# Attention with the first three query tiles made as rows: their probabilities transposed by DMA, and the normalisation moved from GpSimd to VectorE

**Profiler page.** How to read it: one execution, slowest core, us unless ns; L and a number is a source line. 1 busy time by engine, 2 the same in 40 slices (tenths; PEclk the granted TensorE clock), 3 DMA queues, 4 the chain that set the end, 5 groups by cost and what they waited for, 6 DMA issues and landing times.

```text
span 1250.2 us, 28547 instructions
## 1 busy us (share of the span) xinstructions
PE 1238.9 (99%) x10631; PEld 680.8 (54%) x10631; DVE 952.6 (76%) x2352; ACT 790.6 (63%) x1279; POOL 839.2 (67%) x618
## 2 busy tenths in 40 slices
PE   8999999999999999999999999999999999999999
PEld 5444444444444446666666566666555666666544
DVE  7765788889895668888888888888878888887121
ACT  5664122122230159999998889888888898888600
POOL 2343333333334258999999999999999999999600
PEclk9999999999999999999999999999999999999999
DMA  8669836455733137587764333343694663441241
GB/s 320 185 136 204 203 130 193 135 161 176 204 126 112 44 77 94 70 139 108 107 159 125 119 95 115 124 153 111 145 173 126 149 175 95 112 115 54 86 143 51
DMA packets 198920, 167.15 MB, mean 134 GB/s; under 512 B 100736, under 2 KB 158592, under 8 KB 198784
## 3 DMA queue, kind: packets, MB, share of 16 engines
q1 hardware_dynamic: 182464, 149.60, 48.5%
q10 hardware_dynamic: 16320, 15.73, 4.0%
HBM read 95.68 MB, written 55.71 MB: 121 GB/s over the span
## 4 chain that ended last, share of the span: by engine, by line
PE 92%; SPq 4%; ACT 2%; DMA 1%; DVE 1%; issue 1%; ACTq 0%; DVEq 0%
PE bank L235 10%; PE bank L236 10%; PE bank L237 10%; PE bank L1639 9%; PE bank L890 9%; PE bank L1273 9%; PE bank L1274 9%; PE bank L1275 9%; PE bank L1666 6%; PE bank L1667 3%; SPq L1331 2%; PE bank L680 2%; PE bank L681 2%; PE bank L682 2%; DMA arena<-in_L_attn_wv 1%
## 5 line engine op out<-in xcount | busy, mean ns | idle before, releaser
L1428 POOL TENSOR_TENSOR arena<-arena 128x768 f16<-128x768 f32 x384 | 621.3, 1644 | 36.7 <-ACT arena L1503 32.4
L1503 ACT ACTIVATE arena<-arena 128x768 f16<-128x768 f32 x384 | 322.8, 841 | 9.7
L907 DVE CUSTOM_DVE_ANT_0 bank<-bank,arena 128x128 f32<-128x128 f32 (+3 forms) x512 | 244.7, 497 | 71.0 <-PE bank L890 70.7
L1496 ACT ACTIVATE arena<-bank 128x512 f32<-128x512 f32 x448 | 254.4, 582 | 23.7 <-PE bank L1639 23.7
L235 PE MATMUL bank<-wslot,xnT_h 128*128 128x512 f16 x632 | 239.6, 379 | 1.0 <-DVE arena L1570 1.0
L237 PE MATMUL bank<-wslot,xnT_l 128*128 128x512 f16 x632 | 238.7, 378 | 0.0
L236 PE MATMUL bank<-wslot,xnT_h 128*128 128x512 f16 x632 | 238.5, 377 | 0.0
L1639 PE MATMUL bank<-arena 98*128 98x128 f16 (+3 forms) x1152 | 219.5, 271 | 2.3 <-DMA arena<-arena 2.1
L890 PE MATMUL bank<-arena 96*128 96x512 f16 (+3 forms) x768 | 220.2, 326 | 0.0
L1072 POOL TENSOR_TENSOR arena<-arena 128x512 f32<-128x512 f32 x32 | 50.1, 1566 | 228.1 <-DVE arena L1138 228.0
L1273 PE MATMUL bank<-xnT_h,arena 128*128 128x512 f16 x512 | 194.1, 379 | 0.0
(11 more groups left out here) (129 smaller groups left out, 1602.3 us busy)
## 6 DMA issues: line engine op xcount, KB each, us to landing
arena<-in_L_attn_x SPq DMA_DIRECT2D x34, 256.0 KB, 3.1
arena<-v_scr SPq DMA_DIRECT2D x64, 130.0 KB, 2.5
q_scr<-arena ACTq DMA_DIRECT2D x64, 128.0 KB
w_scr<-arena SPq DMA_DIRECT2D x32, 256.0 KB, 3.1
arena<-q_scr SPq DMA_DIRECT2D x64, 128.0 KB, 2.6
arena<-k_scr SPq DMA_DIRECT2D x64, 128.0 KB, 2.5
wslot<-w_scr SPq DMA_DIRECT2D x16, 512.0 KB, 4.5
y_scr<-arena SPq DMA_DIRECT2D x32, 256.0 KB, 2.1
```

The source lines that it names most:

```text
L1428: nc.gpsimd.tensor_tensor(p_l[:, n % 2, cs], p32[:, cs], p_h[:, n % 2, cs], ALU.subtract).then_inc(s_lop, 1)
L1496: act.activation(p32[:, 512 * u:512 * u + 512], src, ACT.Exp, scale=scales[n % H // HG]).then_inc(s_exp, 1)
L1503: act.activation(p_h[:, n % 2, at:end], p32[:, at:end], ACT.Copy).then_inc(s_hi, 1)
```

**Old kernel.**

| what | value |
|---|---|
| time, median of 3 runs (range) | 1252.22 us (1251.72 to 1252.45) |
| time of the profiled execution | 1252.3 us |
| its span | 1250.2 us |
| PE, PEld busy | 1238.9 us (99%), 680.8 us (54%) |
| DVE busy | 952.6 us (76%) |
| ACT busy | 790.6 us (63%) |
| POOL busy | 839.2 us (67%) |
| chain that ended last | PE 92%, SP queue 4%, ACT 2% |

**Task.**

```python
# x: (2, 1024, 1024) f32, 32 heads of 32
xn = layernorm(x)
q, k, v = (heads(xn @ w) for w in (wq, wk, wv))
q, k = rotary(q), rotary(k)
scores = einsum('bhqd,bhkd->bhqk', q, k) / sqrt(32)
probs = softmax(where(causal, scores, lowest))
o = einsum('bhqk,bhkd->bqhd', probs, v)
out = x + o @ wo + xn @ dequantize(W_q, scale, zero).T
```

**Patch.** Of the 36 blocks, the six that belong to the first three query tiles (`EARLY = 3`) are no longer computed transposed. Their masked scores, which DVE already makes as rows for the maximum, are written to SBUF; DVE makes a bias from their maxima, ACT takes the exponential in three instructions (128, 256 and 384 columns) and casts the 768 columns to f16 behind the next head's first exponential, POOL subtracts for the low half, and two DMA transposes put the halves into `p_h` and `p_l`. The two f16 row buffers are double. 30 transposed blocks in 8 units remain (the last has two blocks); diagonal blocks 3 to 6 are masked in unit 4, block 7 in unit 7. The normalisation moves from POOL to DVE, in halves, with the sum kept in PSUM. The order of PE, ACT, DVE and POOL in a head is changed to match. For the first two heads the rows are made ahead of the loop.

```diff
-BLOCKS = [(0, t) for t in range(1, 8)] + [(6, 7)] + [(1, t) for t in range(2, 6)] + [(2, t) for t in range(3, 7)] + \
-         [(t, t) for t in range(8)] + \
-         [(1, 6), (1, 7), (5, 6), (5, 7)] + [(2, 7), (4, 5), (4, 6), (4, 7)] + [(3, t) for t in range(4, 8)]
-DIAGONAL = (4, 5)
+EARLY = 3
+BLOCKS = [(j, t) for j in range(3) for t in range(3, 7)] + [(3, t) for t in range(4, 8)] + \
+         [(t, t) for t in range(3, 7)] + \
+         [(4, 5), (4, 6), (4, 7), (0, 7)] + [(5, 6), (5, 7), (1, 7), (2, 7)] + [(6, 7), (7, 7)]
+LATE = len(BLOCKS)
+BLOCKS += [(j, t) for t in range(EARLY) for j in range(t + 1)]
+DIAGONAL = 4
-UNITS = len(BLOCKS) // UNIT
+UNITS = -(-LATE // UNIT)
+PW = 6 * P
-HIGHS = 6
+HIGHS = LATE * P // PW
-SEGMENTS_AFTER_UNIT = [(0,), (1,), (2, 3), (4,), (5,), (6, 7), (8,), (9, 10), (11,)]
+LAST_EARLY = 6
+SEGMENTS_AFTER_UNIT = [(0,), (1,), (2, 3), (4,), (5, 6), (7, 8), (9, 10), (11,)]
...
+        row_first = [words(24664, PW), words(25432, PW)]
+        row_h = [words(at, PW // 2).bitcast(F16) for at in (23128, 26200)]
+        row_l = [words(at, PW // 2).bitcast(F16) for at in (23512, 24000)]
...
-            if diagonal:
+            if t < EARLY:
...
+                elif t == 0 and n > 2:
+                    wait(dve, s_row_l, n)
+                at = t * (t + 1) // 2 * P
+                nc.vector.tensor_tensor_reduce(row_scores(n)[:, at:at + w], src, later_keys[:, 512 - w:512], 1.0, -3.0e38,
+                                               ALU.add, ALU.max, dst).then_inc(s_max, 1)
+            elif diagonal:
...
+        def row_scores(n):
+            return row_first[n] if n < 2 else p32[:, LATE * P:]
+
+        def row_bias(dve, n):
+            g = n % H // HG
+            wait(dve, s_max, NSEG * n + LAST_EARLY + 1)
+            wait(dve, s_row_e, EARLY * (n - 1))
+            nc.vector.scalar_tensor_tensor(less_max[:, n % 2], mx[:, n % 2, 0, 0:EARLY], -1.0,
+                                           exp_scale[:, g:g + 1].to_broadcast([P, EARLY]),
+                                           ALU.mult, ALU.mult).then_inc(s_less, 1)
+
+        def row_exp(act, n, t):
+            wait(act, s_less, n + 1)
+            cs = slice(t * (t + 1) // 2 * P, (t + 1) * (t + 2) // 2 * P)
+            act.activation(row_scores(n)[:, cs], row_scores(n)[:, cs], ACT.Exp, bias=less_max[:, n % 2, t:t + 1],
+                           scale=scales[n % H // HG]).then_inc(s_row_e, 1)
+
+        def row_high(act, n):
+            wait(act, s_row_e, EARLY * (n + 1))
+            wait(act, s_row_l, n - 1)
+            wait(act, s_turn_h[n % 2], 16 * (n // 2))
+            act.activation(row_h[n % 2], row_scores(n), ACT.Copy).then_inc(s_row_h, 1)
+
+        def row_low(pool, n):
+            wait(pool, s_row_h, n + 1)
+            wait(pool, s_turn_l[n % 2], 16 * (n // 2))
+            nc.gpsimd.tensor_tensor(row_l[n % 2], row_scores(n), row_h[n % 2], ALU.subtract).then_inc(s_row_l, 1)
...
+                if n == NGRP * CH - 1:
+                    row_low(pool, 0)
+                    row_low(pool, 1)
...
+                    for k in range(2):
+                        for t in range(EARLY):
+                            row_exp(act, k, t)
+                        row_high(act, k)
                     v_high(act, 0)
...
+            def turn_rows(n):
+                cs = slice(LATE * P, len(BLOCKS) * P)
+                wait(sp, s_pv, QT * (n - 2) + EARLY)
+                for ready, src, part, moved in ((s_row_h, row_h, p_h, s_turn_h), (s_row_l, row_l, p_l, s_turn_l)):
+                    wait(sp, ready, n + 1)
+                    sp.dma_start_transpose(part[:, n % 2, cs].rearrange("p (b s) -> p b s", s=P),
+                                           src[n % 2]).then_inc(moved[n % 2], 16)
...
+                if n + 1 < PAIRS:
+                    turn_rows(n + 1)
                 if moved_group(n) is not None and moved_group(n)[0] < BY_PE:
...
                 if n >= 1:
-                    low(n - 1, 2)
+                    low(n - 1, 4)
+                    if n + 1 < PAIRS:
+                        row_low(pool, n + 1)
                 if n >= 3:
                     head_low(n - 3)
-                if n >= 2:
-                    normalise(n - 2)
                 low(n, 0)
                 low(n, 1)
...
+                low(n, 2)
+                low(n, 3)
...
             for n in range(PAIRS):
                 exps(n, 0)
+                if 1 <= n < LAST:
+                    row_high(act, n + 1)
                 exps(n, 1)
                 high(n, 0)
...
                 exps(n, 5)
+                rows(n + 2, 0)
                 if n >= 2:
                     head_high(n - 2)
+                high(n, 3)
+                rows(n + 2, 1)
                 exps(n, 6)
-                high(n, 3)
+                rows(n + 2, 2)
                 exps(n, 7)
-                high(n, 4)
-                exps(n, 8)
...
-                high(n, 5)
+                high(n, 4)
...
-                nc.vector.tensor_reduce(osum[:, n % 2, ts], sums[:, :, 0:2 * HD].rearrange("p t (r d) -> p t d r", r=2),
-                                        AX.X, ALU.add).then_inc(s_c[half], 1)
+                total = turn[half][:, 384:512].rearrange("p (t d) -> p t d", d=HD)
+                nc.vector.reciprocal(rsum[:, n % 2, ts], sums[:, :, 2 * HD]).then_inc(s_sum, 1)
+                nc.vector.tensor_reduce(total, sums[:, :, 0:2 * HD].rearrange("p t (r d) -> p t d r", r=2),
+                                        AX.X, ALU.add).then_inc(s_sum, 1)
+                dve.wait_ge(s_sum, 4 * n + 2 * half + 2)
+                nc.vector.tensor_tensor(o32[:, n % 2, ts], total, rsum[:, n % 2, ts].unsqueeze(2).to_broadcast([P, 4, HD]),
+                                        ALU.mult).then_inc(s_c[half], 1)
...
-                maxima(4, 5)
-                mask(n, 4)
-                maxima(5, 6)
-                mask(n, 5)
-                maxima(6, 9)
+                mask(n)
+                maxima(4, LAST_EARLY + 1)
+                if n + 2 < PAIRS:
+                    row_bias(dve, n + 2)
+                maxima(LAST_EARLY + 1, 9)
                 if n >= 1:
                     sum_parts(n - 1, 0)
-                maxima(9, NSEG)
+                maxima(9, 11)
+                mask_last(n)
+                maxima(11, NSEG)
...
-                        fill(filler, 1)
+                        fill(filler, 2 if u == 4 else 1)
...
-                        for t in {5: (0, 1, 2), 6: (3,), 7: (4, 5), 8: (6, 7)}.get(u, ()):
+                        for t in {3: (0, 1, 2), 5: (3,), 6: (4, 5), 7: (6, 7)}.get(u, ()):
```

More of the change, by code:

```diff
@@ L34 @@
 MASKED = 2.0 ** 60
-BLOCKS = [(0, t) for t in range(1, 8)] + [(6, 7)] + [(1, t) for t in range(2, 6)] + [(2, t) for t in range(3, 7)] + \
-         [(t, t) for t in range(8)] + \
-         [(1, 6), (1, 7), (5, 6), (5, 7)] + [(2, 7), (4, 5), (4, 6), (4, 7)] + [(3, t) for t in range(4, 8)]
-DIAGONAL = (4, 5)
+EARLY = 3
[5 more added lines that the diff above has]
+DIAGONAL = 4
 SLOT = {jt: n for n, jt in enumerate(BLOCKS)}
 UNIT = 4
-UNITS = len(BLOCKS) // UNIT
-CHUNK = 3
-CHUNKS = UNITS // CHUNK
-CW = CHUNK * UNIT * P
-HIGHS = 6
+UNITS = -(-LATE // UNIT)
+PW = 6 * P
+HIGHS = LATE * P // PW
 SEGMENTS = [(t, 0, 512, False) for t in range(4, QT)] + \
@@ L78, in piece_at, with unit_blocks @@
     return 8 + (p - FIRST_T) // 2, p % 2
+def unit_blocks(u):
+    return min(UNIT, LATE - u * UNIT)
 def unit_runs(u):
     runs = []
-    for k in range(UNIT):
+    for k in range(unit_blocks(u)):
         j, t = BLOCKS[u * UNIT + k]
@@ L797, in build @@
         rsum = words(23112, 16).rearrange("p (k t) -> p k t", k=2)
-        osum = words(23640, 512).rearrange("p (k t d) -> p k t d", k=2, t=QT)
         later_keys_T = words(23008, 64).bitcast(BF16)
-        later_keys = words(24152, 256).bitcast(BF16)
+        later_keys = words(24400, 256).bitcast(BF16)
         p32 = words(4096, 4608)
@@ L805, in build @@
         p_l = words(13312, 4608).bitcast(F16).rearrange("p (k n) -> p k n", k=2)
+        row_first = [words(24664, PW), words(25432, PW)]
+        row_h = [words(at, PW // 2).bitcast(F16) for at in (23128, 26200)]
+        row_l = [words(at, PW // 2).bitcast(F16) for at in (23512, 24000)]
+        less_max = words(23896, 2 * EARLY).rearrange("p (k t) -> p k t", k=2)
         o32 = words(17920, 512).rearrange("p (k t d) -> p k t d", k=2, t=QT)
@@ L832, in build @@
         s_lop = sem("probs_low_pool_ready")
+        s_less = sem("row_bias_ready")
+        s_row_e = sem("row_probs_ready")
+        s_row_h = sem("row_probs_high_ready")
+        s_row_l = sem("row_probs_low_ready")
+        s_turn_h = [sem(f"row_probs_high_turned{k}") for k in range(2)]
+        s_turn_l = [sem(f"row_probs_low_turned{k}") for k in range(2)]
         s_pv = sem("pv_tile_ready")
         s_c = [sem(f"pv_half_summed{k}") for k in range(2)]
-        s_norm = sem("head_normalised")
+        s_sum = sem("pv_sums_and_reciprocals_ready")
```

(98 more changed lines are left out.)

**Effect.** Change in run time: +1.9%.

The kernel takes 1274.88 us (median of four runs, 1273.28 to 1282.17) where the one before took 1252.15 beside it: a ratio of 1.0193, 95% interval 1.0154 to 1.0232. The profiled execution took 1274.7 us, its span is 1272.9 us. The change made the kernel slower by 22.7 us; a gain of 13 had been forecast.

A forecast was written before the change was run, and what follows sets the result against it. PE and POOL were taken as near the limit of an 11.23 us head, ACT not far behind; 1252 - 16 (some 57 heads at 0.28) + 3 (rows ahead of the loop) = 1239 us, range 1226 to 1257.

The forecast's parts named there:

- PE is relieved of six blocks, 0.35 us a head, and POOL of the normalisation: Per head: PE computes 30 transposed blocks for 36, saving 0.35 us; POOL loses 0.61 us; limits fall to 10.85 and 10.26.
- The forecast of 10.95 us a head: Steady head: 11.23 us before, about 10.95 after, with some of PE's 0.35 us lost in waits.
- The sum: Whole kernel: 1252 us before, less 16 for the heads, plus 3 for the rows ahead, gives 1239 us.
- the rival: ACT, also held by DVE's bias, waits 0.9 us a head more: head 11.45, time about 1266 us; chance of slower 0.19.
- ACT rises to about 10.5 us a head, so some of the gain is lost in waits: ACT, at 10.13 us a head, gets two instructions more, about 0.18 us each; PE, ACT and POOL then within 0.6 us.
- a small bias: DVE per head: with two multiplications near 0.3 us and waits, less most of one mask, 9.44 + 0.5 = 9.95 us.
- Heads 57 in number would each save 0.28 us, 16 us in all: Steady stretch: some 57 heads each save 0.28 us, 16 us in all.
- The rows ahead of the loop cost 3 us once: Before the loop: rows of two heads, on ACT then POOL with two subtractions, cost about 3 us once.

**Why the prediction was wrong.**

The kernel became slower by 22.7 us (1274.88 us, ratio 1.0193) where 1239 us had been forecast. The main cause of the slowdown is the pair of DMA transposes that each head now adds to SyncE's queue: the three stretches of heads in which bulk loads are due lost 16.2 of the 22.7 us, and with the transposes left out from the third head on, and the instructions of ACT, DVE, POOL and PE kept, they lost almost nothing and the kernel took 1257.48 us, 17.4 less. The second cause, of the same size when it is taken away alone, is one small DVE instruction, the bias: with its scale read from PSUM the kernel took 1256.85 us, 18.0 less. It took back the gain of every undisturbed head. With both taken away the kernel took 1243.22 us, a ratio of 0.9940 to the kernel before; the two savings overlap by some 4 us.

- *PE is relieved of six blocks, 0.35 us a head, and POOL of the normalisation.* Right in kind, too large in size. With both costs away a head took 10.98 us against 11.24 before, 0.26 us less, and PE alone made up the chain. The forecast of 10.95 us a head was that of this state. (The sum has two small slips: 11.23 less 0.35 is 10.88 and not 10.85, and the rival's 11.45 us a head gives 1267.5 and not 1266; neither moves the forecast.)
- *ACT rises to about 10.5 us a head, so some of the gain is lost in waits.* ACT did rise to about 10.6 us (31.74 us busy in three heads), and its load was not the limit: with the bias shortened and the same ACT instructions a head fell to 10.99 us. ACT's new cast of the rows, 0.83 us, does stand in the same chain from head to head as the bias; whether moving it would have freed the head as well was not tried. The rival, ACT waiting 0.9 us a head more for the bias, named the right instruction but the wrong victim: an undisturbed head stayed at 11.26 us and ACT's idle time in it fell from 1.18 to 0.69 us; it was DVE's next maximum, and PE's segment behind it, that waited.
- *DVE gains "a small bias".* This step failed. The bias has 3 numbers per partition and was priced by its size; it lasted about 1.01 us in the undisturbed heads, because it began while POOL was in a subtraction and ended when that subtraction ended. It stood in the chain from head to head and took all of the 0.26 us that PE had gained. That it is the second SBUF input beside a running POOL which costs this is shown twice: with one input moved to PSUM it took 161 ns in place of 946, with POOL's work unchanged, and in the changed kernel itself the five of 64 biases that began while POOL was idle took 162 to 164 ns, where the other 59 ended within 24 ns of the end of a POOL instruction. The Trainium skill, page "SBUF — State Buffer", section "Who interferes with whom", says that a DVE instruction with two SBUF inputs contends with a GpSimd instruction that reads SBUF; this trace agrees (946 ns with both inputs in SBUF, 161 with one).
- *The transposes.* They stand in no term of the sum, and this is the omission that changed the sign. Each holds SyncE's queue for about 1.3 us, which the kernel before already showed on its loads of the transposed output (two issues, start us, length us):

```profile
904.60 2.62 SPq L1331 DMA_TRANSPOSE xnT_h<-o_scr  x2
```

Two more a head raised the DMA share of undisturbed heads from 0.37 to 0.69. In most heads that was free. Where bulk loads are due, the small DMAs of the row maxima were issued late or sat behind a bulk load (6.08 us to land in head 19), PE waited up to 3.1 us for them, and behind the longer waits its matmuls started 0.43 us apart for a while. Heads 17 to 20 went from 44.80 to 49.70 us, heads 42 to 45 from 47.70 to 56.70, heads 51 and 52 from 22.50 to 24.80. In heads 17 to 20 the order of issue is the mechanism and not the load on the DMA engines: with all transposes kept and the small DMAs put ahead of the bulk loads, they fell to 45.10 us at an unchanged DMA share (1.07 after 1.08). The same run also spread the loads of the transposed output over more heads; heads 42 to 45 fell to 46.30 us and the kernel took 1263.87 us, 11.0 less.
- *Heads 57 in number would each save 0.28 us, 16 us in all.* They saved nothing as the change stood.
- *The rows ahead of the loop cost 3 us once.* By head 5 the loss was 1.8 us, and with both costs away it was nothing at all, so the rows themselves showed none of the 3 us.

Left open: heads 6 to 16, in which the V pieces are made, took 11.60 us after against 11.24 before. Leaving out the transposes did not change that; shortening the bias brought them to 11.33. What the last 0.09 us are was not tried.

**What to carry to other kernels.**

Price every instruction that a change adds by what it touches, and not by its size alone: ask of each DVE instruction whether both inputs lie in SBUF while POOL works there, and if so put one in PSUM. Add up the issue time of each queue per iteration, and do it for the heaviest iterations and not for the mean; what the next iteration waits for goes ahead of the bulk loads. When two limits come down together, look at the order between engines for the chain that closes next, since one wait of a microsecond in it takes the whole gain.

**What the runs showed of the hardware.**

- A DMA transpose of 128x768 f16 within SBUF held SyncE's queue for about 1.3 us (2.6 us for two), where plain loads of 64 to 130 KB held it for 0.4 to 0.6 us. From issue to landing it took 4.1 us (median).
- A DVE instruction on 128x3 f32 lasted 946 ns on average beside running POOL subtractions with both inputs in SBUF, and 161 ns with one of them in PSUM; with both in SBUF and POOL idle it took 162 to 164 ns.
- A DMA of 2 KB issued right behind a bulk load of weights, in a head with a DMA share of 1.11 (641.40 to 656.50 us), took 6.08 us to land.
- The granted clock of heads 42 to 45 was 0.91 on average. Behind PE's waits of 1.99 and 3.03 us there, and of 3.07 us in head 19, it fell to about 0.5, which is 1.2 GHz, for a few microseconds (starts of 512 columns 0.43 us apart, then 0.22 at 2.4 GHz); behind waits of 1.42 us there and of 1.67 us in head 52 it stayed at 1.00.
